# One-hots and selection tables of a graph network from 16-bit operands, tiles innermost

## Chip, cores and metric

The kernel runs on one core of a Trainium2 chip. The metric is the device time of one launch in microseconds. Before the change three runs gave 6633.16 (the median), 6645.1 and 6629.04 us.

## What is computed

Four graph layers run one after the other over x (100000 nodes, 64 features), all on the same 50000 edges (src, dst), which come sorted by dst. Each layer works on a normalized x and is added to x:

```
h = relu(layernorm(x)); x = x + L0(h)   # two graph convolutions and a gate
h = relu(layernorm(x)); x = x + L1(h)   # two graph convolutions
h = relu(layernorm(x)); x = x + L2(h)   # attention over the edges, softmax by src
h = relu(layernorm(x)); x = x + L3(h)   # four rounds: convolution, layernorm
# a convolution, with self-loops; deg counts a node's incoming edges and itself
h = x @ W
out = segment_sum(h[src] * rsqrt(deg[src]) * rsqrt(deg[dst]), dst) + b
```

## The kernel before

**Layout.** The nodes are cut into 98 blocks of 1024 (NG = 98), each of 8 groups (GB) of 128 nodes, so a block is a tile of 128 x 512 numbers (256 KB). The edges are cut into NT = 392 tiles of 128. Tensors in SBUF have four buffers (`q`, or `q % 2` for those with two).

**Stages.** After some preparation come ten passes over the 98 blocks: FIRST (the entry: layernorm, relu, scaling; it writes `table[0]` and also the selection tables), CONV_A, CONV_GATE, CONV_B, CONV_RES (the four convolutions), ATT_RES (attention), ROUND_A, ROUND_B, ROUND_C and LAST. Within a pass each engine runs its own loop over the blocks, written out by hand in `steps`: every part of the work of a block stands at an offset (`at(n, u, it, off)`), and engines meet on semaphores that count blocks. A pass can begin its gathers once the table of the pass before is stored.

**The sort and the degrees (0 to 283 us).** The attention needs the edges sorted by the group of their source, so the kernel sorts them by counting. `sort_edges` on DVE makes, for 16 tiles at a time (CH = 16, 25 chunks), `hi_hot` (L935): for every edge a row of 98 numbers in bf16, 1 at the edge's group. PE uses them as weights (L1508), against `lo_hot`, and sums counts in PSUM. ACT moves the counts to SBUF in another order (L696), DVE scans them, L954 to L957 split them in two bf16 parts. In a second phase DVE makes per chunk `hi_hot_t` (L977) and in `degree_hot` two one-hots, `near_hot` (48 wide, L941) and `node_hot` (128 wide, L943), from which PE sums the degrees (L1494); in between PE compares the groups within a tile (L1524, L1526), ACT clips the result (L702), PE sums positions (L1536, L1538), and after every 32 tiles DVE turns them into places (L963 to L969). POOL scatters the edges to their places with one indirect DMA a tile (`sort_scatter`, L655): 294 ahead of all else on its queue, 98 later in CONV_GATE. DVE then finds the start of every group's edges, `dloc` (L1043, the two edge tiles of each group, 2 x 784 numbers), checks, and sets a flag.

**The selection tables.** A group of 128 nodes takes its edges from at most two neighbouring edge tiles. For each block a table says, for every group and each of its two tiles (16 pairs, `j` or `k`), and each edge on the partitions, which of the 128 nodes the edge goes to. FIRST makes it on DVE, as bytes (L1433, 2048 per partition), and stores it (`sel_d`, 256 KB a block, sent by SP). Each of the eight passes with a convolution loads it again (SP, two blocks ahead, as soon as ACT has cast the block four before), ACT casts it from bytes to float32 (`fast_select`, L764, into `sel32` with two buffers), and PE multiplies: 16 pairs of group and tile, each with a 128 x 128 slice of `sel32` as weights (L1678), 32 instructions of a block's 40 to 48. The messages come from POOL's gathers (L640, four a block, in a ring of 16).

**What else stands around it.** In FIRST, DVE does per block `var` (L1428), the table (L1433), `rstd` (L1441, L1442) and `tnew` (L1445). ACT does `aT` (L810), `sq` (L815), `std` (L819) and eight small products into `hh` (L826). In a round, ACT does per block the cast (L764), `std` (L773), eight products (L780), `aT` (L786) and `sq` (L802), 12 instructions; in CONV_GATE 9, with two loads of activation tables; in CONV_RES and LAST 4. In CONV_A and CONV_B it does 2. SP, which issues the loads and stores of a block in a fixed order, waits in LAST for `tnew` before it issues the next loads.

The table's form and its cast before the change:

```
sel = sel_room[:, 0:S4 * GB * P].bitcast(U8).rearrange("p (a k n) -> p a k n", a=S4, n=P)
...
nc.scalar.copy(sel32[:, q % 2].rearrange("p k n -> p (k n)"), sel[:, q].rearrange("p k n -> p (k n)"))
```

## Time and profile before

| | |
|---|---|
| median of the three runs | 6633.16 us |
| the profiled execution | 6656.71 us |
| its span | 6655.0 us |
| sort, degrees, starts | 0 to 283 us |
| FIRST | 283 to 685 us |
| first gather of CONV_A | 700.2 us |
| CONV_A, CONV_GATE, CONV_B, CONV_RES | from 700 to about 3230 us |
| ATT_RES | about 3230 to 4300 us |
| ROUND_A to LAST | about 4300 to 6655 us |

The profile shows what each engine was busy with (PE is TensorE, PEld its loading of weights, DVE VectorE, ACT ScalarE, POOL GpSimd, SP the queue that issues most DMAs) and, where an engine waited, who released it. An engine's mean share over the span says little here, since the ten passes differ; the table by stage says more. Timelines give start and duration of each instruction, so overlaps of two engines can be read off. Instructions of one engine overlap by some 0.1 us where nothing keeps them apart. PEclk is the granted TensorE clock as a share of 2.4 GHz.

### The profile page before, as it was taken

How to read it: one execution, taken by the hardware profiler on the slowest of the kernel's cores; microseconds unless marked ns; L12 is line 12 of the kernel's file. 1: busy time of each engine (PE TensorE's matmuls, PEld its weight loads, DVE VectorE, ACT ScalarE, POOL GpSimd, SP SyncE). 2: the span in 40 equal slices, each digit the busy share in tenths (PEclk: the TensorE clock that was granted, in tenths of full speed). 3: DMA queues.
4: the chain of work that ended last, by engine and by line, in shares of the span. 5: the costliest groups of instructions: out<-in, count | busy, mean ns of one | idle time of the engine just before them, and what ended most of it. 6: DMA issues, size and time to landing. Idle time of an engine off the chain costs nothing.

```text
span 6655.0 us, 163917 instructions
## 1 busy us (share of the span) xinstructions
PE 5437.5 (82%) x44500; PEld 5219.2 (78%) x44501; DVE 5183.5 (78%) x8444; ACT 4113.6 (62%) x7445; POOL 4572.5 (69%) x4327
## 2 busy tenths in 40 slices
PE   5555699799997998888577778699979979996887
PEld 4344699799997997888577777689979969996887
DVE  8899355499996554999588788678868868886898
ACT  2378344499995443555244444389979979994554
POOL 2888777677644776776477777477757757776773
PEclk9777899899998999999677776699989989998999
DMA  1277566476664665887333333355645545564665
GB/s 53 89 264 264 147 178 179 139 220 217 213 205 153 178 178 150 244 244 242 101 103 104 103 101 101 101 154 169 169 130 168 168 134 162 170 171 141 197 200 173
DMA packets 668130, 1094.42 MB, mean 164 GB/s; under 512 B 137070, under 2 KB 138502, under 8 KB 667928
## 3 DMA queue, kind: packets, MB, share of 16 engines
q1 hardware_dynamic: 529944, 962.81, 43.4%
q0 software_dynamic: 137984, 129.13, 12.1%
q8 instruction: 101, 1.65, 0.1%
q14 instruction: 101, 0.83, 0.0%
HBM read 705.25 MB, written 386.18 MB: 164 GB/s over the span
## 4 chain that ended last, share of the span: by engine, by line
POOL 34%; DMA 18%; issue 16%; DVE 14%; PE 14%; ACT 2%; DVEq 1%; SPq 0%; POOLq 0%; ACTq 0%
DMA ring<-table,src_row 16%; POOL ring L640 15%; POOL ring L651 11%; PE pC L1678 10%; POOL sorted_d L655 7%; PE pB L1697 2%; DVE z L1296 2%; DVE z L1300 1%; DVE mean L1332 1%; DMA sel_room<-sel_d 1%; DVE asum L1287 1%; DVE xc L1334 1%; PE pA L1687 1%; ACT sel L764 1%; DVE xnew L1323 1%
## 5 line engine op out<-in xcount | busy, mean ns | idle before, releaser
L640 POOL DMA_INDIRECT ring<-table,src_row x3136 | 3216.2, 1026 | 1427.2 <-issue 805.3
L1678 PE MATMUL pC<-ring,sel 128*128 x25088 | 2986.9, 278 | 532.6 <-DMA ring<-table,src_row 328.7
L1678 PEld LDWEIGHTS pC<-ring,sel 128*128 128x128 f32 x25088 | 2888.6, 193 | 658.7 <-issue 641.8
L764 ACT CAST sel<-sel_room 128x2048 f32<-128x2048 uint8 x784 | 1482.7, 1891 | 449.8 <-DMA sel_room<-sel_d 246.5
L1287 DVE TENSOR_TENSOR asum<-pC,own 128x512 f32<-128x512 f32 x784 | 536.4, 684 | 658.4 <-PE pC L1678 655.8
L786 ACT COPY aT<-pA 128x512 f32<-128x512 f32 x784 | 446.2, 569 | 581.4 <-PE pA L1687 579.3
L655 POOL DMA_INDIRECT sorted_d<-kept x392 | 590.0, 1505 | 237.8 <-issue 125.9
L1296 DVE TENSOR_TENSOR z<-pB,dinv 128x512 f32<-128x512 f32 x784 | 540.0, 689 | 260.4 <-PE pB L1697 254.1
L780 ACT ACTIVATE tnew<-xc,dinv 128x64 f32<-128x64 f32 x2352 | 591.6, 334 | 1.6 <-DVE xc L1352 1.6
L651 POOL DMA_INDIRECT ring<-table,src_key x392 | 382.2, 975 | 209.2 <-issue 119.2
L802 ACT ACTIVATE sq<-xc 128x512 f32<-128x512 f32 x294 | 185.3, 630 | 518.5 <-DVE xc L1334 518.4
L1747 PEld LDWEIGHTS pC<-pay_in,sel 128*128 128x128 f32 x3136 | 471.8, 239 | 16.1 <-issue 16.1
L1747 PE MATMUL pC<-pay_in,sel 128*128 x3136 | 466.2, 321 | 13.8 <-DVE z L1370 12.6
L1687 PE MATMUL pA<-ident,asum 128*128 128x128 f32 x3136 | 476.0, 274 | 0.6 <-DVE asum L1287 0.5
L1280 DVE TENSOR_REDUCE var<-sq 128x8 f32<-128x512 f32 x686 | 466.5, 680 | 4.2 <-ACT sq L802 3.5
L651 POOL DMA_INDIRECT ring<-table,dst_key x392 | 379.7, 969 | 119.5 <-issue 119.5
L1697 PE MATMUL pB<-wcent,aT 128*128 128x128 f32 x3136 | 418.6, 277 | 20.2 <-ACT aT L786 20.2
L1697 PE MATMUL pB<-wsb,aT 128*128 128x128 f32 x3136 | 416.4, 276 | 10.9 <-DVE hh L1307 4.6
L1697 PEld LDWEIGHTS pB<-wcent,aT 128*128 128x128 f32 x3136 | 384.3, 193 | 21.7 <-ACT aT L786 21.7
L1697 PEld LDWEIGHTS pB<-wsb,aT 128*128 128x128 f32 x3136 | 382.6, 192 | 11.8 <-issue 7.2
L1687 PEld LDWEIGHTS pA<-ident,asum 128*128 128x128 f32 x3136 | 374.7, 155 | 1.4 <-DVE asum L1287 1.2
L773 ACT ACTIVATE std<-var,eps 128x8 f32<-128x8 f32 x686 | 205.6, 300 | 217.2 <-DVE var L1280 213.1
...
## 6 DMA issues: line engine op xcount, KB each, us to landing
...
sel_room<-sel_d SPq DMA_DIRECT2D x784, 256.0 KB
own<-table SPq DMA_DIRECT2D x784, 256.0 KB
xres<-xnew SPq DMA_DIRECT2D x294, 256.0 KB
xt<-xres SPq DMA_DIRECT2D x294, 256.0 KB
...
ring<-table,src_row POOLq DMA_INDIRECT x3136
...
```

The lines of the kernel that those rows point to most:

```text
L640: pool.indirect_dma_start(ring[:, (b % RB) * U + j, :], None, table[k - 1], bass.IndirectOffsetOnAxis(ap=row["src"][:, b * U + j:b * U + j ...
L651: pool.indirect_dma_start(msgs[:, b % MB, j, h * D:(h + 1) * D], None, table[CONV_RES], bass.IndirectOffsetOnAxis(ap=rows[:, b * U + j:b * ...
L655: pool.indirect_dma_start(sorted_d, bass.IndirectOffsetOnAxis(ap=posi[:, t:t + 1], axis=0), pair[:, t, :], None).then_inc(s["sorted_out"], 16)
L764: nc.scalar.copy(sel32[:, q % 2].rearrange("p k n -> p (k n)"), sel[:, q].rearrange("p k n -> p (k n)")).then_inc(s["f_sel"], 1)
L780: ins = nc.scalar.mul(tnew[:, q, j * D:(j + 1) * D], xc[:, q, j * D:(j + 1) * D], dinv[:, bass.ds(m * GB + j, 1)])
L1280: nc.vector.tensor_reduce(var[:, q, :], b3(sq[:, q % 2, :]), AX_X, ALU.add).then_inc(s["f_var"], 1)
L1287: nc.vector.tensor_tensor(asum[:, q % 2, :], pC[q % 2][:], own[:, q, :], ALU.add).then_inc(s["f_add"], 1)
L1296: link(nc.vector.tensor_tensor(zt, b3(y_bank(k, q)[:]), col(dinv, m), ALU.mult))
L1678: ins = nc.tensor.matmul(pC[q % 2][:, j * D:j * D + width], sel32[:, q % 2, 2 * j + e, :], columns[:, bass.ds(spot[2 * j + e], width)], st ...
L1687: ins = nc.tensor.transpose(pA[q % 2][:, j * P:(j + 1) * P], asum[:, q % 2, j * P:(j + 1) * P], ident[:])
L1697: ins = nc.tensor.matmul(y[:, j * P:(j + 1) * P], aT[:, q % 2, j * P:(j + 1) * P], w, start=True, stop=True)
L1747: ins = nc.tensor.matmul(sum_ps[:, j, 0:PAY], sel32[:, q8 % 2, 2 * j + e, :], pay_cols[:, bass.ds(spot[2 * j + e], PAY)], start=e == 0, st ...
```

## The change

**One-hots of the sort.** The numbers that are compared (`gk`, `lo_d`, `near_d`) are kept in bf16 (`gk_h`, `lo_h`, `near_h`), and so is a table `iota_rep` (128 numbers, each 16 times), made once. `hi_hot`, `node_hot` and `near_hot` now lie with the 16 tiles of a chunk innermost: (n, t) where it was (t, n). DVE's operands all have 16 bits and step 1 innermost. PE reads the weights and the moving operand of one tile, `[:, c % 2, :, j]`, with 16 elements (32 bytes) from one to the next.

**Selection tables.** The 128 places of a pair are split in two halves of 64. `half_at` is the place within the half, `half_weight` is 1 for the first half and 256 for the second. For each block DVE makes the one-hot `half_hot` of 64 x 16 bf16, and multiplies it with `half_weight` into words of two bytes, `sel_words`; the low byte belongs to the first half, the high byte to the second. The size of the table, its store and its loads stay as they are. ACT's cast now reads the bytes in the order (pair, half, place) from a table that lies as (place, pair, half): 32 bytes from one byte to the next. What it writes is as before.

```diff
-        sel = sel_room[:, 0:S4 * GB * P].bitcast(U8).rearrange("p (a k n) -> p a k n", a=S4, n=P)
+        sel = sel_room[:, 0:S4 * GB * P].bitcast(U8).rearrange("p (a n j h) -> p a j h n", a=S4, j=2 * GB, h=2)
...
-        lo_d, near_d = (aT[:, j, 0:NT] for j in range(2))
+        sel_words = sel_pairs.bitcast(U16).rearrange("p a (n j) -> p a n j", j=2 * GB)
+        near_d = aT[:, 0, 0:NT]
+        lo_h, near_h, gk_h = (flat2(aT).bitcast(BF16)[:, (2 + j) * NT:(3 + j) * NT] for j in range(3))
+        iota_rep = hhT[:].rearrange("p a b -> p (a b)").bitcast(BF16).rearrange("p (n t) -> p n t", t=CH)
+        half_at, half_weight = (flat2(own).bitcast(BF16)[:, j * 2 * NBLK:(j + 1) * 2 * NBLK] for j in range(2))
+        half_hot = flat2(gate).bitcast(BF16).rearrange("p (u n j) -> p u n j", u=2, j=2 * GB)
         near_base = flat2(asum)[:, 0:NT]
-        node_hot = flat2(xnew).bitcast(BF16).rearrange("p (u t n) -> p u t n", u=2, t=CH)
+        node_hot = flat2(xnew).bitcast(BF16).rearrange("p (u n t) -> p u n t", u=2, t=CH)
...
-                    nc.scalar.copy(sel32[:, q % 2].rearrange("p k n -> p (k n)"), sel[:, q].rearrange("p k n -> p (k n)")).then_inc(s["f_sel"], 1)
+                    nc.scalar.copy(sel32[:, q % 2].rearrange("p j (h n) -> p j h n", h=2), sel[:, q]).then_inc(s["f_sel"], 1)
...
-                link(nc.vector.tensor_tensor(near_d, near_d, near_base, ALU.subtract))
+                link(nc.vector.tensor_tensor(near_h, near_d, near_base, ALU.subtract))
+                link(nc.vector.tensor_copy(iota_rep, iota_b[:, 0:P].unsqueeze(2).to_broadcast([P, P, CH])))
...
-                    nc.vector.tensor_tensor(hi_hot[:, c % 2, 0:w, :], gk[:, c * CH:c * CH + w].unsqueeze(2).to_broadcast([P, w, NG]),
-                                            iota_b[:, 0:NG].unsqueeze(1).to_broadcast([P, w, NG]), ALU.is_equal).then_inc(s["h_ready"], 1)
+                    nc.vector.tensor_tensor(hi_hot[:, c % 2, :, 0:w], gk_h[:, c * CH:c * CH + w].unsqueeze(1).to_broadcast([P, NG, w]),
+                                            iota_rep[:, 0:NG, 0:w], ALU.is_equal).then_inc(s["h_ready"], 1)
...
-                    nc.vector.tensor_tensor(node_hot[:, c % 2, 0:w, :], lo_d[:, c * CH:c * CH + w].unsqueeze(2).to_broadcast([P, w, P]),
-                                            iota_b[:, 0:P].unsqueeze(1).to_broadcast([P, w, P]), ALU.is_equal).then_inc(s["h_ready"], 1)
+                    nc.vector.tensor_tensor(node_hot[:, c % 2, :, 0:w], lo_h[:, c * CH:c * CH + w].unsqueeze(1).to_broadcast([P, P, w]),
+                                            iota_rep[:, :, 0:w], ALU.is_equal).then_inc(s["h_ready"], 1)
...
             nc.vector.tensor_copy(flag[:], checks[0:1, 6:7]).then_inc(s["flag_ready"], 1)
+            by_block = dloc[:].rearrange("p k b -> p b k")
+            pairs = lambda t: t.rearrange("p (b k) -> p b k", k=2)
+            link(nc.vector.tensor_scalar(pairs(hits), by_block, float(D), None, ALU.is_ge))
+            nc.vector.tensor_scalar(half_weight, hits, 255.0, 1.0, ALU.mult, ALU.add)
+            link(nc.vector.scalar_tensor_tensor(pairs(half_at), pairs(hits), float(-D), by_block, ALU.mult, ALU.add))
...
-                    nc.vector.tensor_tensor(sel[:, q].rearrange("p (b k) n -> p k b n", k=2),
-                                            dloc[:, :, bass.ds(m * GB, GB)].unsqueeze(3).to_broadcast([P, 2, GB, P]),
-                                            iota_b[:, 0:P].unsqueeze(1).unsqueeze(1).to_broadcast([P, 2, GB, P]), ALU.is_equal).then_inc(s["sel_made"], 1)
+                    link = linker("chx", k, m, 1)
+                    link(nc.vector.tensor_tensor(half_hot[:, q % 2], half_at[:, bass.ds(m * 2 * GB, 2 * GB)].unsqueeze(1).to_broadcast([P, D, 2 * GB]),
+                                                 iota_rep[:, 0:D, :], ALU.is_equal))
+                    nc.vector.tensor_tensor(sel_words[:, q], half_hot[:, q % 2],
+                                            half_weight[:, bass.ds(m * 2 * GB, 2 * GB)].unsqueeze(1).to_broadcast([P, D, 2 * GB]), ALU.mult).then_inc(s["sel_made"], 1)
...
-                            ins = nc.tensor.matmul(pC[h][:, a - h * NBLK // 2:b - h * NBLK // 2], node_hot[:, c % 2, j, :], near_hot[:, c % 2, j, a - base:b - base],
+                            ins = nc.tensor.matmul(pC[h][:, a - h * NBLK // 2:b - h * NBLK // 2], node_hot[:, c % 2, :, j], near_hot[:, c % 2, a - base:b - base, j],
...
-                        ins = nc.tensor.matmul(COUNT_BANKS[t // 64][0:NG, t % 64 * GB:t % 64 * GB + GB], hi_hot[:, c % 2, j, :], lo_hot[:, t, :], start=True, stop=True)
+                        ins = nc.tensor.matmul(COUNT_BANKS[t // 64][0:NG, t % 64 * GB:t % 64 * GB + GB], hi_hot[:, c % 2, :, j], lo_hot[:, t, :], start=True, stop=True)
```

DVE's instructions in FIRST, in the steady part of the unrolled start, before:

```order
L1433 TENSOR_TENSOR sel_room<-dloc,iota_b 128x2x8x128 x2
L1428 TENSOR_REDUCE var<-sq 128x8
L1433 TENSOR_TENSOR sel_room<-dloc,iota_b 128x2x8x128
L1441 RECIPROCAL rstd<-std 128x8
L1442 TENSOR_TENSOR rstd<-rstd,dinv 128x8
L1445 SCALAR_TENSOR_TENSOR tnew<-pB,rstd 128x512
L1428 TENSOR_REDUCE var<-sq 128x8
L1433 TENSOR_TENSOR sel_room<-dloc,iota_b 128x2x8x128
L1441 RECIPROCAL rstd<-std 128x8
L1442 TENSOR_TENSOR rstd<-rstd,dinv 128x8
```

and now, where `gate` holds `half_hot`, `own` holds `half_at` and `half_weight`, and `hhT` holds `iota_rep`:

```order
L1448 TENSOR_TENSOR sel_room<-gate,own 128x1024
L1440 TENSOR_REDUCE var<-sq 128x8
L1446 TENSOR_TENSOR gate<-own,hhT 128x1024
L1448 TENSOR_TENSOR sel_room<-gate,own 128x1024
L1455 RECIPROCAL rstd<-std 128x8
L1456 TENSOR_TENSOR rstd<-rstd,dinv 128x8
L1459 SCALAR_TENSOR_TENSOR tnew<-pB,rstd 128x512
L1440 TENSOR_REDUCE var<-sq 128x8
L1446 TENSOR_TENSOR gate<-own,hhT 128x1024
L1448 TENSOR_TENSOR sel_room<-gate,own 128x1024
L1455 RECIPROCAL rstd<-std 128x8
L1456 TENSOR_TENSOR rstd<-rstd,dinv 128x8
L1459 SCALAR_TENSOR_TENSOR tnew<-pB,rstd 128x512
```

Where one instruction of 2048 stood between `var` and `rstd`, two of 1024 stand, and the second waits for the first. Nothing else moves in FIRST. On the other engines the instructions stand in the same order as before; only their operands differ. DVE has four instructions more outside of FIRST: the copy into `iota_rep` ahead of the sort, and three behind the flag for `half_at` and `half_weight`.

## Rows read from the trace of the kernel before

**Rows 1.** The page: busy us of each engine, share of the span, instructions.
```profile
PE 5437.5 (82%) x44500; PEld 5219.2 (78%) x44501; DVE 5183.5 (78%) x8444; ACT 4113.6 (62%) x7445; POOL 4572.5 (69%) x4327
```

**Rows 2.** The page: the chain that ended last, by line.
```profile
DMA ring<-table,src_row 16%; POOL ring L640 15%; POOL ring L651 11%; PE pC L1678 10%; POOL sorted_d L655 7%; PE pB L1697 2%; DVE z L1296 2%; DVE z L1300 1%; DVE mean L1332 1%; DMA sel_room<-sel_d 1%; DVE asum L1287 1%; DVE xc L1334 1%; PE pA L1687 1%; ACT sel L764 1%; DVE xnew L1323 1%
```

**Rows 3.** Stages: from:to, length, busy PE, PEld, DVE, ACT, POOL (instructions), PEclk, DMA share, GB/s.
```profile
150.00:200.00 50.00, 41.40 (x752) 31.24 (x750) 49.45 (x53) 25.77 (x44) 45.12 (x17) 0.86 0.28 90
283.00:685.00 402.00, 204.51 (x1176) 173.65 (x1176) 369.12 (x490) 312.53 (x1079) 333.13 (x204) 0.77 0.78 258
800.00:900.00 100.00, 98.34 (x855) 95.67 (x855) 54.03 (x79) 47.32 (x40) 76.28 (x78) 1.00 0.63 176
1290.00:2060.00 770.00, 742.88 (x6491) 726.76 (x6489) 712.74 (x1246) 702.46 (x863) 456.85 (x448) 1.00 0.66 208
2660.00:3220.00 560.00, 480.71 (x4127) 463.07 (x4125) 514.47 (x852) 289.58 (x377) 367.15 (x355) 1.00 0.79 239
4960.00:5460.00 500.00, 447.35 (x3843) 431.25 (x3841) 429.33 (x720) 453.98 (x1089) 353.81 (x335) 0.98 0.56 162
6080.00:6650.00 570.00, 477.82 (x4050) 460.71 (x4048) 516.14 (x856) 296.07 (x374) 381.23 (x348) 0.98 0.66 191
```

**Rows 4.** DVE groups by form: shapes, count | busy us, mean ns | idle before.
```profile
L943 DVE TENSOR_TENSOR xnew<-aT,iota_b 128x2048 bf16<-128x2048 f32 x24 | 54.7, 2279 | 0.0
L935 DVE TENSOR_TENSOR xnew<-h,iota_b 128x1568 bf16<-128x1568 f32 x24 | 40.9, 1782 | 0.0
L941 DVE TENSOR_TENSOR pay_in<-aT,iota_b 128x768 bf16<-128x768 f32 x24 | 22.7, 945 | 0.0
L977 DVE TENSOR_SCALAR own<-z,pcol 98x2048 bf16<-98x2048 bf16 x24 | 19.4, 808 | 0.0
L1088 DVE TENSOR_SCALAR xc<-dloc 128x1568 f32<-128x1568 f32 x1 | 1.0, 977 | 0.0
```

**Rows 5.** Timelines in the sort: start, duration, engine, line, shapes, count.
```profile
30.58 20.50 DVE L935 TENSOR_TENSOR xnew<-h,iota_b 128x1568 bf16<-128x1568 f32 x12
34.12 1.41 PEld L1508 LDWEIGHTS pC<-xc,xnew 128*98 128x98 bf16 x16 [0.30 <-DVE xnew L935]
...
139.00 0.69 PEld L1494 LDWEIGHTS pC<-pay_in,xnew 128*128 128x128 bf16 x16
```

**Rows 6.** Groups by form, ACT and DVE: contiguous operands, and those with a step.
```profile
L764 ACT CAST sel<-sel_room 128x2048 f32<-128x2048 uint8 x784 | 1482.7, 1891 | 449.8 <-DMA sel_room<-sel_d 246.5 <-PE pC L1678 203.2
L786 ACT COPY aT<-pA 128x512 f32<-128x512 f32 x784 | 446.2, 569 | 581.4 <-PE pA L1687 579.3 <-issue 2.1
L696 ACT COPY sel<-pC 98x512 f32<-98x512 f32 x2 | 2.2, 1084 | 42.7 <-PE pC L1508 42.7
...
L957 DVE CAST sel_room<-ring 98x3136 bf16<-98x3136 int32 x1 | 3.0, 2961 | 0.0
L954 DVE TENSOR_SCALAR sel<-ring 98x3136 int32<-98x3136 int32 x1 | 1.8, 1795 | 0.0
L1102 DVE CAST h<-hhT 98x512 f32<-98x512 int32 x1 | 0.4, 406 | 0.0
```

**Rows 7.** Waits in LAST (6080 to 6650): total us, times, longest.
```profile
PE pC L1678 <- ACT sel L764: 69.0, 69, 2.6
```

**Rows 8.** Timelines of DVE and POOL in FIRST and at its end.
```profile
292.16 0.69 DVE L1428 TENSOR_REDUCE var<-sq 128x8 f32<-128x512 f32 x1 [3.97 <-ACT sq L815]
...
403.38 2.28 DVE L1433 TENSOR_TENSOR sel_room<-dloc,iota_b 128x2048 uint8<-128x2048 f32 x1
...
675.80 0.69 DVE L1445 SCALAR_TENSOR_TENSOR tnew<-pB,rstd 128x512 f32<-128x512 f32 x1
...
404.12 2.38 POOL L655 DMA_INDIRECT sorted_d<-kept  x1 [0.30 <-issue]
...
698.91 0.96 POOL L655 DMA_INDIRECT sorted_d<-kept  x1 [0.31 <-issue]
700.18 0.98 POOL L640 DMA_INDIRECT ring<-table,src_row  x1 [0.30 <-issue]
```

More of the change, by code:

```diff
@@ L12 @@
 U8 = mybir.dt.uint8
+U16 = mybir.dt.uint16
 P = 128
@@ L203, in gnn_kernel @@
         group_lay = hh[0:TP, 2, :].bitcast(BF16)[:, 0:512]
-        hi_hot = flat2(xnew).bitcast(BF16)[:, 0:2 * CH * NG].rearrange("p (u t g) -> p u t g", u=2, t=CH)
+        hi_hot = flat2(xnew).bitcast(BF16)[:, 0:2 * CH * NG].rearrange("p (u g t) -> p u g t", u=2, t=CH)
         lo_hot = flat2(xc).bitcast(BF16)[:, 0:NT * GB].rearrange("p (t s) -> p t s", s=GB)
@@ L912, in sort_edges @@
                 link(nc.vector.tensor_scalar(bits[:, 0, :], bits[:, 0, :], 10, None, ALU.logical_shift_right))
-                nc.vector.tensor_copy(gk, bits[:, 0, :])
+                nc.vector.tensor_copy(gk_h, bits[:, 0, :])
                 link(nc.vector.tensor_copy(sk, bits[:, 1, :]))
@@ L916, in sort_edges @@
                 link(nc.vector.tensor_scalar(bits[:, 1, :], key["dst"][:], 7, None, ALU.logical_shift_right))
-                nc.vector.tensor_copy(lo_d, bits[:, 0, :])
+                nc.vector.tensor_copy(lo_h, bits[:, 0, :])
                 link(nc.vector.tensor_copy(near_d, bits[:, 1, :]))
-                link(nc.vector.tensor_tensor(near_d, near_d, near_base, ALU.subtract))
+                link(nc.vector.tensor_tensor(near_h, near_d, near_base, ALU.subtract))
+                link(nc.vector.tensor_copy(iota_rep, iota_b[:, 0:P].unsqueeze(2).to_broadcast([P, P, CH])))
                 dve.wait_ge(s["srow_in"], 16)
@@ L940, in degree_hot @@
                     dve.wait_ge(s["h_used"], NCH + max(c - 1, 0))
-                    nc.vector.tensor_tensor(near_hot[:, c % 2, 0:w, :], near_d[:, c * CH:c * CH + w].unsqueeze(2).to_broadcast([P, w, NEAR]),
-                                            iota_b[:, 0:NEAR].unsqueeze(1).to_broadcast([P, w, NEAR]), ALU.is_equal)
-                    nc.vector.tensor_tensor(node_hot[:, c % 2, 0:w, :], lo_d[:, c * CH:c * CH + w].unsqueeze(2).to_broadcast([P, w, P]),
-                                            iota_b[:, 0:P].unsqueeze(1).to_broadcast([P, w, P]), ALU.is_equal).then_inc(s["h_ready"], 1)
+                    nc.vector.tensor_tensor(near_hot[:, c % 2, :, 0:w], near_h[:, c * CH:c * CH + w].unsqueeze(1).to_broadcast([P, NEAR, w]),
+                                            iota_rep[:, 0:NEAR, 0:w], ALU.is_equal)
+                    nc.vector.tensor_tensor(node_hot[:, c % 2, :, 0:w], lo_h[:, c * CH:c * CH + w].unsqueeze(1).to_broadcast([P, P, w]),
+                                            iota_rep[:, :, 0:w], ALU.is_equal).then_inc(s["h_ready"], 1)
                 nc.vector.memset(counts[:, 0:1], 0.0)
@@ L1267, in _ @@
             Z_LINKS = {CONV_A: 2, CONV_B: 2, CONV_GATE: 2, CONV_RES: 2, ATT_RES: 2, ROUND_A: 1, ROUND_B: 1, ROUND_C: 1, LAST: 1}
-            X_LINKS = {k: 2 if k == CONV_GATE else 1 for k in LN_RELU[1:]}
+            X_LINKS = {k: 2 if k == CONV_GATE else 1 for k in LN_RELU}
             N_LINKS = {k: 2 for k in LN_RELU} | {CONV_RES: 1} | {k: 3 for k in ROUNDS} | {LAST: 4}
```

4 lines of the change are left out of this document (2 added, 2 removed).

## The prediction

> **What bounds the kernel now.** I read the page's busy shares first [rows 1]: PE 82%, DVE 78%, POOL 69%, ACT 62%. No engine bounds the whole program, so I took the chain by line [rows 2]: gathers (L640), edge gathers (L651), the product with the selection tables (L1678) and 7% of scatters (L655). Then I took the table by stage [rows 3], because a price counts only in a stage that waits for it. In the sort (0 to 283 us) DVE is busy 49.45 of 50 us. In FIRST (283 to 685) DVE has 369 of 402 us, ACT 313, and the DMA share is 0.78. In CONV_GATE ACT has 702 of 770 us, in the rounds 454 of 500, in CONV_RES and LAST only about half. The span is 6655.0 us, the profiled execution 6656.7, the median of the runs 6633.2; I work out differences on the first two and put them on the median.
>
> **The sort's one-hots.** Before, L935 (1568 elements) takes 1782 ns, L941 (768) 945, L943 (2048) 2279 [rows 4]: one element a cycle. Afterwards all three operands have 16 bits and stride 1 innermost. The trace has no two-operand instruction of that kind. Its bounds are no gain at all and the rate of L1088, which does 1568 elements in 977 ns, two a cycle [rows 4]. I take the second: 0.98, 0.56 and 1.22 us. By the Trainium skill ("VectorE: DVE Perf Modes", the perf-mode tier table), tensor_tensor runs doubled on bf16 and single on fp32, 1224 against 2293 ns at 2048 elements; that is the same sum.
>
> But PE stands right behind. In the count phase a chunk of 16 tiles costs PE 1.41 us of weight loads and DVE 20.50/12 = 1.71 us [rows 5]. So 25 chunks give back 25 x (1.71 - 1.50) = 5 us, not 20. In the second phase PE is busy 41.4 of 50 us [rows 3], so of its 115 us (99.5 to 214.8 on DVE's timeline) at most 17% goes; I take 12. That holds only if PE reads its operands as fast as now, and it doesn't read them as now: `hi_hot[:, c % 2, :, j]` and `node_hot[:, c % 2, :, j]` step 16 elements, 32 bytes, from one weight column to the next.
>
> **What a stepped read costs** decides this change, since ACT gets one too. L770 (now L764) reads its bytes as (j, h, n) out of (n, j, h): 32 bytes from one to the next, 2048 times. Before, they lie side by side and take 1891 ns, of which 185 are fixed (2048 at 1.2 a ns are 1707) [rows 6]. Two rows have a large step. ACT's L696 writes 512 elements 1568 bytes apart in 1084 ns; the same copy without the step takes 569 (L786): (1084 - 142)/512 = 1.84 ns, 2.2 cycles an element. DVE's L957 reads 3136 words 1568 bytes apart in 2961 ns where L954 takes 1795: 1.71 times as long without the fixed 157 ns. A step of 8 bytes, in L1102, costs nothing (406 ns for 512). So a read that finds a new place each time is slower, on both engines that show one; neither row is ACT reading SBUF. For L764 the bounds are 1.89 us (ACT's reads free; less is excluded, the elements are as many and already go one a cycle), 3.10 by DVE's factor and 3.94 by ACT's write. I take 2 cycles an element, between the two: 2048 x 1.67 + 185 = 3.60 us, +1.71 us, 784 times.
>
> The Trainium skill ("Advanced Engine Details and Errata", SBUF Cachelines) speaks against this change: lines of 16 bytes, full rate only with at least two accesses to a line. By it a step of 8 bytes is free and one of 32 is not, and the trace agrees where it has a row. For a size, "GPSIMD Engine Reference" (Performance pitfalls for Q7 kernels) gives 2.9 against 1.9 cycles for GpSimd. Carried over to ACT that is an estimate of 2.8 us for the cast and of about 6850 us for the kernel.
>
> **Where the dearer cast shows.** Blocks are counted by ACT's instructions.
> - Rounds A to C: 1089/12 = 90.75 blocks in 500 us, 5.51 us each, of them ACT 454/90.75 = 5.00. Add 1.71, and 0.15 for the gaps that stay between its instructions (my choice): 6.86. The waits that ACT has now go away, since it is the last. +1.35 x 98 x 3 = +397 us.
> - CONV_GATE: 863/9 = 95.9 blocks in 770 us, 8.03 each, ACT 7.33. 7.33 + 1.71 + 0.15 = 9.19: +1.16 x 98 = +114 us.
> - CONV_RES and LAST: 377/4 and 374/4 blocks, 5.94 and 6.10 us, ACT 3.1, so ACT has room. But PE waits there for the cast: 69.0 us in 69 waits in LAST [rows 7]. The load of a table is issued behind the previous block's output, is cast and then multiplied, two blocks ahead. The cast is thus in a ring that closes once in three blocks: +1.71/3 x 98 x 2 = +112 us; nothing if the ring has slack.
> - CONV_A and CONV_B: PE is busy 98.3 of 100 us with 855/40 = 21.4 blocks, 4.68 us each, and ACT 47.3 [rows 3]; the two buffers of `sel32` leave a whole block for the cast: nothing. If ACT's cast went over 4.5 us, this cover would be gone.
> - ATT_RES makes its tables on DVE: untouched.
>
> **The sort with stepped reads.** With 2 cycles a column, the count phase's 1.41 becomes about 2.9 us a chunk: 25 x 1.2 = +30. In the second phase 16 loads in 0.69 us [rows 5] become 1.4: 25 x 0.7 = +18 against the 17 to 20 us that DVE sets free, so -2. The copy that makes `iota_rep` adds 2. Sum +30 us; with free reads -15.
>
> **FIRST.** The table took 2.28 us of DVE a block; two products of 1024 take about 0.7 each, +0.04 for the link: 0.86 us less, of a block of 3.92. ACT stops this at 313/98 = 3.19, the DMA share of 0.78 at 3.1/0.9. I take 3.4: -51 us. The three instructions for `half_at` and `half_weight` (1568 elements each, some 4.6 us) lie beside the wait of 3.97 us in which FIRST's first blocks fill [rows 8].
>
> POOL must be looked at too. A scatter takes 0.96 us, but 2.38 when it starts under the table's instruction [rows 8]: 404.12 to 406.50, while DVE reads two SBUF operands from 403.38 to 405.66; 0.84 us after that it ends. So POOL gets two scatters done per block, 294 in all, and it is the last: DVE's last table is written at 676.5, POOL's last scatter ends at 699.9 and the first gather starts at 700.2, where FIRST's stores would have let it start some 9 us after DVE, near 685 (my guess). Afterwards DVE holds that read for 1.4 us in two pieces. Blocks are shorter, but at two to two and a half scatters in each, and some 15 more of them before FIRST (shorter holds in the sort), POOL ends with FIRST or ahead of it: the tail of 15 us goes. Should POOL keep its two in 3.9 us, FIRST's 51 us would be lost.
>
> **Sum:** +30 - 51 - 15 + 397 + 114 + 112 = +587 us; 6633 + 587 = 7220. With a cast of 3.10 us: rounds +0.85 x 294 = 250, CONV_GATE 65, the rings 79, the rest -36: 6990. With 3.94: 497 + 147 + 134 - 36: 7375. This case's own range is 6950 to 7390.
>
> **The rivals.**
> 1. *ACT and PE read with a step of 32 bytes as fast as now.* Then -15 - 51 - 15 = -81: 6552. For it: 1-byte elements ask little of a port, ACT isn't shown reading with a step, and DVE's row is less than twice as slow. Against it: both rows that step are slower. It decides below a cast of about 2.3 us: ACT has 5.51 - 5.00 - 0.15 = 0.36 us to spare in a round's block, the rings take 24 us of the 36 won, and 0.1 us more on ACT takes the rest.
> 2. *A small surcharge*, the cast at 2.2 to 2.4 us, PE's reads dear: gain and loss cancel, 6600 to 6680. For it: ACT may keep several reads on their way at once. Against it: no row shows a surcharge so small.
> 3. *The 16-bit operands double nothing.* Two instructions of 1024 take 1.22 us each, 2.45 for 2.28, FIRST +17 us where I had -51, and the tail stays; with free reads 6650, with dear ones 7300. Against it: L1088 and L977 (2048 in 808 ns) [rows 4] show that DVE has faster rates, for one operand.
>
> **Chances.** Dear cast (with or without doubling) 0.65, at 7220; free reads 0.28; small surcharge or no doubling with free reads 0.07. A measurement tells 0.3%, 20 us, from no change. Faster 0.29, same 0.06, slower 0.65. The likeliest case has no 8 in 10, so the range reaches to the free reads: 6540 to 7380.
>
> **What would show it.** In the profile afterwards L770 at 3.6 us (wrong at 1.9); L942 at 0.98, L950 at 1.22 and the two of FIRST near 0.7 us each; weight loads of the count phase at 2.9 us per 16; ACT over 95% busy in the rounds at 6.9 us a block, and CONV_A at 4.7 as before; the first gather at 660 to 670 us (near 620 with free reads). The prediction is wrong if L770 keeps its 1.9 us, whatever else happens, or if the rounds' blocks stay at 5.5 us beside a dear cast.

## The result, and the profile after

The changed kernel takes 7403.2 us (median of 4 runs, 7396.4 to 7426.9), the kernel before 6639.1: ratio 1.115, 95% interval 1.113 to 1.117, so 11.5% slower. The profiled execution has a span of 7425.2 us against 6655.0, +770 us. Forecast were 7220 us and +587; the range ended at 7380. Busy time by engine and the chain by line, as [rows 1] and [rows 2] show them for the kernel before:

```profile
PE 5636.3 (76%) x44500; PEld 5423.1 (73%) x44501; DVE 5135.4 (69%) x8546; ACT 5660.5 (76%) x7445; POOL 4414.5 (59%) x4327
...
PE pC L1692 18%; POOL ring L657 10%; ACT sel L770 10%; ACT tnew L786 6%; POOL ring L646 5%; DMA ring<-table,src_row 4%; PE pB L1711 4%; ACT sq L808 2%; PE pA L1701 2%; DMA sel_room<-sel_d 2%; ACT aT L792 2%; PE pB L1729 1%; ACTq L786 1%; ACT std L779 1%; DVE z L1308 1%
```

ACT has 1547 us more than before, and its cast (L770, formerly L764), 1% of the chain in [rows 2], is 10% of it now. The stages, as in [rows 3]; the columns are from:to, length, busy PE, PEld, DVE, ACT, POOL, then PEclk, DMA share, GB/s:

```profile
150.00:250.00 100.00, 99.30 (x1300) 80.79 (x1299) 58.84 (x93) 44.44 (x76) 83.55 (x55) 0.70 0.23 76
336.00:660.00 324.00, 164.95 (x1172) 140.85 (x1172) 280.38 (x588) 309.42 (x1077) 191.34 (x183) 0.95 0.94 315
800.00:900.00 100.00, 98.37 (x857) 95.78 (x856) 53.29 (x77) 85.72 (x41) 76.53 (x78) 1.00 0.63 178
1300.00:2100.00 800.00, 664.69 (x5813) 648.92 (x5814) 642.52 (x1114) 794.99 (x772) 424.05 (x411) 1.00 0.58 182
2760.00:3460.00 700.00, 531.84 (x4012) 520.14 (x4013) 497.96 (x819) 473.76 (x367) 374.61 (x346) 0.89 0.62 187
5200.00:5800.00 600.00, 433.13 (x3592) 417.49 (x3590) 408.53 (x653) 567.26 (x976) 353.00 (x345) 0.94 0.43 127
6760.00:7400.00 640.00, 508.62 (x3993) 492.48 (x3994) 498.26 (x817) 470.90 (x364) 358.90 (x345) 0.92 0.58 166
```

Read down ACT: in CONV_GATE (fourth row) it has 795 of 800 us and in the rounds (sixth) 567 of 600; it sets the pace there. In CONV_A (third) it has 86 of 100 instead of 47, and the number of instructions that PE gets through is unchanged. In CONV_RES and LAST no engine is near 100%, and PEclk has dropped to 0.89 and 0.92 from 1.00 and 0.98: no busy share explains these two. In the sort (first row) DVE has room now and PE has none. The groups behind that, ACT's cast, DVE's instructions, PE's two stepped weight loads and the product that reads its moving operand with the same step:

```profile
L770 ACT CAST sel<-sel_room 128x2048 f32<-128x2048 uint8 x784 | 3110.7, 3969 | 303.7 <-PE pC L1692 156.9 <-DMA sel_room<-sel_d 146.4
...
L1448 DVE TENSOR_TENSOR sel_room<-gate,own 128x1024 uint16<-128x1024 bf16 x98 | 67.9, 693 | 12.5 <-DVE gate L1446 0.2
L1446 DVE TENSOR_TENSOR gate<-own,hhT 128x1024 bf16<-128x1024 bf16 x98 | 66.9, 682 | 1.3 <-issue 1.3
L1508 PEld LDWEIGHTS pC<-pay_in,xnew 128*128 128x128 bf16 x412 | 37.7, 153 | 0.3 <-issue 0.3
L1508 PE MATMUL pC<-pay_in,xnew 128*128 128x48 bf16 x352 | 38.0, 278 | 0.0
L950 DVE TENSOR_TENSOR xnew<-aT,hhT 128x2048 bf16<-128x2048 bf16 x24 | 29.2, 1218 | 0.0
L1522 PEld LDWEIGHTS pC<-xc,xnew 128*98 128x98 bf16 x128 | 23.5, 280 | 32.7 <-DVE xnew L942 32.7
L942 DVE TENSOR_TENSOR xnew<-aT,hhT 128x1568 bf16<-128x1568 bf16 x24 | 23.3, 976 | 43.2 <-PE pC L1522 15.9 <-PE pD L1522 15.6 <-PE pB L1522 11.7
L948 DVE TENSOR_TENSOR pay_in<-aT,hhT 128x768 bf16<-128x768 bf16 x24 | 13.2, 549 | 0.0
```

DVE does what the change is for: 2279 ns became 1218, 1782 became 976, 945 became 549 [rows 4]. But L942 now waits 43 us for PE, whose loads of the counts take 280 ns (198 before) and of the degrees 153 ns (100 before). The degrees' products, which read `near_hot` with the same step, take 278 ns (190 before). ACT's cast went from 1891 ns [rows 6] to 3969.

The places where the time went, in us. "To the first gather" is the start of CONV_A's first gather on POOL's timeline; a stage runs from the first to the last sum of its 98 blocks on DVE's timeline (L1287, now L1299). The experiments are in the same measure:

| kernel | to the first gather | CONV_GATE | CONV_RES | rounds A to C | LAST | median, us |
|---|---|---|---|---|---|---|
| before | 700.2 | 764.5 | 571.0 | 1565.8 | 579.6 | 6639.1 |
| the change | 660.4 | 892.2 | 735.9 | 1988.1 | 673.5 | 7403.2 |
| e1, cast in memory order | 654.3 | 764.0 | 571.3 | 1557.8 | 572.7 | 6599.6 |
| e2, sort alone | 724.6 | 764.2 | 570.8 | 1538.8 | 573.8 | 6663.9 |
| e3, tables alone | 613.0 | 892.0 | 726.4 | 1988.5 | 664.0 | 7375.1 |
| e4, two innermost | 575.6 | 764.3 | 572.6 | 1557.5 | 572.9 | 6507.2 |
| e7, plain cast twice | 699.4 | 868.7 | 659.6 | 1924.3 | 652.9 | 7307.6 |
| e8, PE busy before the wait | 657.6 | 892.3 | 667.1 | 1988.5 | 671.6 | 7349.4 |
| e9, degrees by two | 617.2 | 892.5 | 736.4 | 1990.7 | 668.5 | 7387.9 |
| e10, in LAST too | 652.9 | 892.0 | 666.9 | 1986.9 | 637.7 | 7317.8 |

CONV_A, CONV_B (497 to 504 us in all of them) and ATT_RES don't move. -40 + 128 + 165 + 422 + 94 = +769 of the 770 us. A round with a cast of 1.9 us lasts either 505 to 508 or 520 to 527 us, and executions differ in which, so differences under 20 us in the rounds or in a median mean nothing here. Where the work is the same, the first gather varies too, from 652.9 to 660.4 us (the change, e1, e8, e10), and so do CONV_RES, 726 to 736, and LAST, 664 to 674 (the change, e3, e9).

### The profile page after: what moved, and what is told of

Same layout as the page of the kernel before. It is cut to its first block, busy times and chain, and to the rows that moved or that the text cites. A ratio compares the mean times of both kernels' runs of the same rounds, so it can differ in the third digit from the quotient of the medians.

```text
span 7425.2 us, 164278 instructions
## 1 busy us (share of the span) xinstructions
PE 5636.3 (76%) x44500; PEld 5423.1 (73%) x44501; DVE 5135.4 (69%) x8546; ACT 5660.5 (76%) x7445; POOL 4414.5 (59%) x4327
## 4 chain that ended last, share of the span: by engine, by line
PE 29%; ACT 22%; issue 17%; POOL 15%; DVE 8%; DMA 6%; ACTq 2%; DVEq 0%; SPq 0%; POOLq 0%
PE pC L1692 18%; POOL ring L657 10%; ACT sel L770 10%; ACT tnew L786 6%; POOL ring L646 5%; DMA ring<-table,src_row 4%; PE pB L1711 4%; ACT sq L808 2%; PE pA L1701 2%; DMA sel_room<-sel_d 2%; ACT aT L792 2%; PE pB L1729 1%; ACTq L786 1%; ACT std L779 1%; DVE z L1308 1%
## 5 line engine op out<-in xcount | busy, mean ns | idle before, releaser
L1692 PE MATMUL pC<-ring,sel 128*128 x25088 | 3161.6, 288 | 1147.5 <-ACT sel L770 798.9
L1692 PEld LDWEIGHTS pC<-ring,sel 128*128 128x128 f32 x25088 | 3061.8, 203 | 1275.9 <-issue 1262.7
L770 ACT CAST sel<-sel_room 128x2048 f32<-128x2048 uint8 x784 | 3110.7, 3969 | 303.7 <-PE pC L1692 156.9
L1299 DVE TENSOR_TENSOR asum<-pC,own 128x512 f32<-128x512 f32 x784 | 539.8, 689 | 942.1 <-PE pC L1692 941.0
L786 ACT ACTIVATE tnew<-xc,dinv 128x64 f32<-128x64 f32 x2352 | 616.5, 426 | 1.6 <-DVE xc L1364 1.6
L792 ACT COPY aT<-pA 128x512 f32<-128x512 f32 x784 | 474.8, 606 | 177.0 <-PE pA L1701 176.7
L661 POOL DMA_INDIRECT sorted_d<-kept x392 | 446.3, 1139 | 269.9 <-DVE kept L976 142.5
L808 ACT ACTIVATE sq<-z 128x512 f32<-128x512 f32 x392 | 273.9, 699 | 69.6 <-DVE z L1310 69.4
```

The source lines that it names most:

```text
L770: nc.scalar.copy(sel32[:, q % 2].rearrange("p j (h n) -> p j h n", h=2), sel[:, q]).then_inc(s["f_sel"], 1)
L786: ins = nc.scalar.mul(tnew[:, q, j * D:(j + 1) * D], xc[:, q, j * D:(j + 1) * D], dinv[:, bass.ds(m * GB + j, 1)])
L792: nc.scalar.copy(aT[:, q % 2, :], pA[q % 2][:]).then_inc(s["f_evac"], 1)
L808: nc.scalar.activation(sq[:, q % 2, :], (z if k in ROUNDS else xc)[:, q, :], ACT.Square).then_inc(s["f_sq"], 1)
L1299: nc.vector.tensor_tensor(asum[:, q % 2, :], pC[q % 2][:], own[:, q, :], ALU.add).then_inc(s["f_add"], 1)
L1692: ins = nc.tensor.matmul(pC[q % 2][:, j * D:j * D + width], sel32[:, q % 2, 2 * j + e, :], columns[:, bass.ds(spot[2 * j + e], width)], st ...
```

## Whose time it is: the step alone, and the two parts apart

**e1** keeps the whole change and lets the cast read the bytes as they lie. The permutation is left out, so the tables are scrambled:

```
- nc.scalar.copy(sel32[:, q % 2].rearrange("p j (h n) -> p j h n", h=2), sel[:, q]).then_inc(s["f_sel"], 1)
+ nc.scalar.copy(sel32[:, q % 2].rearrange("p k n -> p (k n)"), sel_pairs[:, q].bitcast(U8)).then_inc(s["f_sel"], 1)
```

> The changed kernel with one edit: ScalarE's cast of the selection tables reads the 2048 bytes of a table in the order in which they lie, instead of one byte every 32. What is left out: the permutation, so that the tables that TensorE gets are scrambled; every instruction, transfer and wait is otherwise the changed kernel's. Theory (the stepped read is the whole cost of the tables on the far side): the cast takes 1.89 us again instead of 3.97, the four kinds of stages that grew (the second convolution +128, the fourth +164, the three rounds +424, the last stage +97) fall back to their lengths of before, the TensorE clock in them returns to 0.98 or more, and the time is 7403 - 812 = 6591 us, within 25. Rival (the cast is slow because of something that stands beside it: the two-byte words' transfers, GpSimd's gathers, VectorE's new instructions): the cast stays above 3 us and the time above 7100.

Measured: 6599.6 us, ratio to before 0.992 (0.989 to 0.995), as the theory has it. Every stage behind the first gather is back at its old length. The cast's group:

```profile
L770 ACT CAST sel<-sel_room 128x2048 f32<-128x2048 uint8 x784 | 1482.7, 1892 | 429.7 <-DMA sel_room<-sel_d 235.7 <-PE pC L1692 194.0
```

All of the +809 us behind the first gather hangs on the order of one read.

**e2** and **e3** are the kernel before with one half of the change's diff each.

> The kernel before with the sort's part of the change alone (one-hots and degrees with 16 tiles innermost), selection tables as before. Theory: TensorE's weight loads with a step of 32 bytes are what costs; count phase 147.7 us to the first scatter (117.1 before) and a second phase that TensorE bounds (5.8 us a chunk of 16 tiles), so the first selection table begins 52 us later than before: 6639 + 52 = 6691, within 8. Rival, as forecast: the second phase costs nothing and only the count phase's 30 us stay: 6669. Rival 2: the sort's part is slow only beside the tables' part (the reuse of the gate's and the convolution's rooms): 6639 within 6.

> The kernel before with the tables' part of the change alone (words of two bytes made by two instructions, stepped cast), the sort as before. Theory (the parts add up): 7403 - 52 = 7351 us, within 15; the first table to the last 314 us at 3.24 us a block, the cast 3.97 us, and the same stage lengths as the whole change. Rival (the parts interact, because a later start of the tables hides GpSimd's tail of scatters): FIRST gains less than the 92 us that it gained with the late start, since GpSimd's gathers then wait for its own scatters, and the time is 7380 or more.

e3: 7375.1 us, ratio 1.109 (1.106 to 1.113). That lies between the two expectations, 9 us above the theory's upper end (7366) and 5 below the rival's 7380, so the median doesn't decide. The first gather does: at 613.0 us it is 87 earlier than before, where 92 had been expected. e2: 6663.9 us, ratio 1.002 (1.000 to 1.004), where the theory had 6691 within 8, and the first gather 24 us later instead of 52. The first table is 43 us late (326.8 us for 283.7; the other part's preparations cost some 5 more, as e3's 289.2 shows). What hid half of it is on POOL's timeline of e2:

```profile
704.67 0.96 POOL L661 DMA_INDIRECT sorted_d<-kept  x1 [0.30 <-issue]
724.62 0.98 POOL L646 DMA_INDIRECT ring<-table,src_row  x1 [18.99 <-DMA table<-tnew]
```

The first gather waits for two trains, FIRST's blocks (with their stores) and POOL's scatters. Before, the scatters came last, 699.9 [rows 8]; in e2 they end 19 us ahead of the stores, because 105 of the 294 were issued before the first table (79 before), in the longer sort. The median is near the 6669 us of the forecast's own account, but not for its reason: the second phase did cost more, and POOL's scatters hid it. So the sort's 43 us cost 24 in e2, and 47 in the whole change (660.4 against e3's 613.0; 40 with e10's 652.9), where the scatters are long done. The medians of the change and of e3 are only 28 us apart, within what executions vary.

## How far a step may go

**e4** keeps 16-bit operands everywhere, but lays only two tables or tiles innermost, in blocks of [node][2], so that ACT's and PE's reads step 4 bytes. The tables' part of it, with JW = 2 (the sort's is alike, with `lo_h` and `near_h`):

```
+ sel_words = sel_pairs.bitcast(U16).rearrange("p a (i n l) -> p a i n l", i=2 * GB // JW, l=JW)
...
+ shape = [P, 2 * GB // JW, D, JW]
+ cut = lambda t: t[:, bass.ds(m * 2 * GB, 2 * GB)].rearrange("p (i l) -> p i l", l=JW).unsqueeze(2).to_broadcast(shape)
+ link(nc.vector.tensor_tensor(half_hot[:, q % 2], cut(half_at), iota_w.unsqueeze(1).to_broadcast(shape), ALU.is_equal))
+ nc.vector.tensor_tensor(sel_words[:, q], half_hot[:, q % 2], cut(half_weight), ALU.mult).then_inc(s["sel_made"], 1)
```

> The changed kernel with the same 16-bit operands, but only two tables (or two tiles of the sort) innermost: within a pair the words alternate, the pairs stand apart. ScalarE's cast then steps 4 bytes and TensorE's weights 4 bytes, VectorE's operands still have step 1 in their innermost run, of 2 elements. Nothing of the computation changes. Theory A (the price of a step comes from how far apart the elements lie, 32 bytes being the dear case): cast below 2.2 us, a chunk's 16 weight loads below 0.9 us, selection tables 3.2 to 3.4 us a block, total 6639 - 92 + (0 to -30 for the sort) = 6520 to 6560. Theory B (any step other than 1 costs the same): cast 3.97 us, weight loads 1.5 us, total 7400 as the whole change. Theory C (VectorE's double rate is lost with inner runs of 2): the tables cost 3.9 us a block or more and the total is 6640 or above even with a cast of 1.9 us.

**e5** and **e6** are the same with 4 and 8 innermost, steps of 8 and 16 bytes.

> As the kernel with two tables or tiles innermost, but four: ScalarE's cast and TensorE's weights step 8 bytes, VectorE's inner runs have 4 elements. Theory (the price follows the distance of the elements, and 4 bytes cost nothing: cast 1.89 us, a degree weight load 97 ns against 153 at 32 bytes): a threshold lies somewhere between 4 and 32 bytes. If 8 bytes are below it, cast 1.89 us and total about 6507. If the price grows in proportion from 4 to 32 bytes, the cast takes 1.89 + 2.08 * 4/28 = 2.2 us, hidden or nearly so, and the total is 6510 to 6580.

> Eight tables or tiles innermost: steps of 16 bytes. With a threshold at or below 16 bytes the cast takes 3.97 us and the total is about 7320 to 7400; with one above 16, 1.89 us and about 6507; in proportion, 1.89 + 2.08 * 12/28 = 2.8 us and 6600 to 6900. The weight loads should go the same way as the cast if both have the same cause.

Measured: e4 6507.2 us, ratio 0.978 (0.975 to 0.980), faster than both kernels and 13 us below theory A's range; e5 6539.4, 0.983 (0.980 to 0.987); e6 7374.1, 1.109 (1.105 to 1.113). e5 and e6 have two executions each. e5 lies between its two expectations (cast 2.09 us for 1.89 or 2.2), and e6 refutes a price in proportion to the step (3.99 us for 2.8). Cast and degree weight loads of e4, e5 and e6, in that order:

```profile
L774 ACT CAST sel<-sel_room 128x2048 f32<-128x2048 uint8 x784 | 1483.0, 1892 | 431.5 <-DMA sel_room<-sel_d 244.5 <-PE pC L1697 187.0
L1513 PEld LDWEIGHTS pC<-pay_in,xnew 128*128 128x128 bf16 x412 | 12.4, 97 | 0.4 <-issue 0.4
```

```profile
L774 ACT CAST sel<-sel_room 128x2048 f32<-128x2048 uint8 x784 | 1639.0, 2091 | 435.0 <-DMA sel_room<-sel_d 247.9 <-PE pC L1697 187.1
L1513 PEld LDWEIGHTS pC<-pay_in,xnew 128*128 128x128 bf16 x412 | 19.9, 118 | 0.4 <-issue 0.4
```

```profile
L774 ACT CAST sel<-sel_room 128x2048 f32<-128x2048 uint8 x784 | 3128.1, 3991 | 323.8 <-DMA sel_room<-sel_d 172.6 <-PE pC L1697 151.1
L1513 PEld LDWEIGHTS pC<-pay_in,xnew 128*128 128x128 bf16 x412 | 36.6, 150 | 0.2 <-issue 0.2
```

Steps of 1 and 4 bytes cost the cast the same, 8 bytes 0.20 us more, 16 bytes the full price, 32 bytes (3969 ns) nothing beyond that. So it isn't the distance as such, nor the number of the read's dimensions, which e4 has in common with the change: the price is there once each read touches a new 16 bytes. That fits the line of the Trainium skill ("Advanced Engine Details and Errata", SBUF Cachelines): 16 bytes, at least two accesses to each. The trace agrees, but for a tenth at 8 bytes, where two accesses share a line. PE's degree loads don't follow it as closely: at 8 bytes they already show 21 of the 56 ns that they gain up to 32. DVE lost nothing with inner runs of two: 1.21 to 1.22 us for 128x2048.

**e11** and **e12** add e4's two halves to the kernel before, one at a time.

> The kernel before with the tables' part alone, laid by two (cast stepping 4 bytes), the sort as before. If the parts are what the traces so far say: the first stage gains 87 us (first gather at 613 us instead of 700), nothing else moves, total 6647 - 87 = 6560, within 12. Rival: GpSimd's gathers, which start earlier, collide with something and give a part back: 6590 or more.

> The kernel before with the sort's part alone, laid by two tiles. The whole by two has its first scatter 11 us and its first table 31 us earlier than before. With the tables made as before, GpSimd's sort scatters (each about 2.3 us beside VectorE's 2.3 us table instructions) end the first stage's preparation, so that the gain is only what GpSimd starts earlier: first gather at 680 to 690 instead of 700, total 6627 to 6640 against 6647. Rival: the whole 31 us stay: 6616 or less.

e11: 6545.0 us, 0.987 (0.984 to 0.989), 3 us below the 6560 within 12 that were expected, first gather at 608.7 for 613; its rival (6590 or more) fell. e12: 6605.0 us, 0.995 (0.993 to 0.997), first gather at 664.0, 36 us earlier than before: my expectation (680 to 690) fell and the rival held. POOL's timeline of e12 shows why:

```profile
662.71 0.96 POOL L663 DMA_INDIRECT sorted_d<-kept  x1 [0.31 <-issue]
663.97 0.98 POOL L648 DMA_INDIRECT ring<-table,src_row  x1 [0.30 <-issue]
```

The scatters still come last, but they moved along with the sort: FIRST begins 34 us earlier with 213 of them left (215 before), at the same pace. The train whose length counts starts where FIRST starts.

## What a longer cast costs where ACT isn't full

**e7** is the kernel before with each plain cast made twice, no step anywhere; the first of the two writes 16-bit numbers into a room that nobody reads.

```
+ nc.scalar.copy(again[:, q % 2], sel[:, q].rearrange("p k n -> p (k n)"))
  nc.scalar.copy(sel32[:, q % 2].rearrange("p k n -> p (k n)"), sel[:, q].rearrange("p k n -> p (k n)")).then_inc(s["f_sel"], 1)
```

> The kernel before, with each cast of a selection table made twice in a row, both reading their bytes in order: the first into a room that nobody reads, the second as before. Nothing is left out. ScalarE is then busy for 3.78 us a table (the stepped cast is 3.97), and there is no stepped read anywhere. Theory (what the stepped cast costs is ScalarE's time alone): the stages grow as under the whole change, each by 0.9 of it: second convolution +115 (128), fourth +148 (164), each round +130 (141), last stage +87 (97), first and third convolution and attention 0; the TensorE groups that follow a long wait for the cast in the fourth convolution take 5.2 us instead of 3.78; total 6647 + 0.9 * 812 = 7378, within 50. Rival (the stepped read also slows others by the way it uses memory: TensorE's weights, VectorE): the stages grow by much less than that, the fourth convolution by less than 80, and the total is below 7300.

Measured: 7307.6 us, ratio 1.100 (1.096 to 1.103), 20 us below the range expected (7328 to 7428), and above the rival's 7300. On ACT's timelines the next instruction starts 3.59 us after the first of the two casts, and 3.80 to 3.87 us after a stepped one: 0.21 to 0.28 apart. In the rounds and in CONV_GATE the growth per block is 1.22 and 1.06 us here, 1.44 and 1.30 under the change: 0.22 and 0.24 apart, the difference of the casts. There it is ACT's time and nothing else. But CONV_RES grew by 89 us where 148 were expected, and the long product groups that were expected behind its waits are missing: the theory lacked something. The change's own timeline of PE in CONV_RES has it (start, us, engine, line, operation, count, idle before):

```profile
3006.97 5.20 PE L1692 MATMUL pC<-ring,sel 128*128 x32 [3.79 <-ACT sel L770]
3012.01 0.61 PE L1701 MATMUL pA<-ident,asum 128*128 128x128 f32 x4
3012.45 1.06 PE L1711 MATMUL pB<-wsb,aT 128*128 128x128 f32 x8
3013.48 3.78 PE L1692 MATMUL pC<-ring,sel 128*128 x32
...
3022.23 5.41 PE L1692 MATMUL pC<-ring,sel 128*128 x32 [3.63 <-ACT sel L770]
```

and the same places of e7:

```profile
3007.60 3.78 PE L1680 MATMUL pC<-ring,sel 128*128 x32 [2.85 <-ACT sel L766]
...
3013.07 3.78 PE L1680 MATMUL pC<-ring,sel 128*128 x32 [0.35 <-DMA ring<-table,src_row]
...
3021.22 3.78 PE L1680 MATMUL pC<-ring,sel 128*128 x32 [3.03 <-ACT sel L766]
```

Under the change every second group of 32 products takes 5.2 to 5.4 us instead of 3.78, and it is the one behind a wait of mostly 3.6 to 3.8 us. The clock, in short stretches of the change's trace (columns as above; the eighth number is PEclk):

```profile
3003.20:3006.90 3.70, 0.00 (x0) 0.00 (x0) 3.60 (x7) 3.70 (x2) 2.88 (x3) 0.96 0.89 285
3007.00:3009.00 2.00, 2.00 (x9) 2.00 (x10) 1.75 (x5) 1.45 (x4) 1.54 (x2) 0.50 0.74 179
3009.00:3011.00 2.00, 2.00 (x16) 2.00 (x15) 0.56 (x1) 2.00 (x1) 0.00 (x0) 0.75 1.08 338
3013.50:3017.00 3.50, 3.50 (x33) 3.50 (x33) 2.91 (x5) 0.00 (x0) 2.71 (x3) 1.00 0.11 20
```

PE stands still for 3.7 us, and then works at 0.50 of full speed, 1.2 GHz of 2.4, before the clock is granted again: 9 products in 2 us at first, then 16. In e7 the waits were shorter, 2.9 to 3.0 us here, and only 5 of 98 groups were slow (over 4.5 us; 47 under the change).

What the wait hangs on is in the change's chain (start, us, what), with `sq` added from ACT's timeline:

```profile
3002.40 0.63 ACT L808 ACTIVATE sq<-xc 128x512 f32<-128x512 f32 x1 [4.35 <-DVE xc L1346]
...
3002.94 3.91 ACT sel L770
3006.97 5.20 PE pC L1692 x32
3012.62 0.91 PE pB L1711 x8
3013.67 0.70 DVE z L1308
3014.39 0.70 DVE z L1312
3015.31 0.70 DVE xnew L1337
3016.04 0.70 DVE mean L1344
3016.85 0.70 DVE xc L1346
3018.11 3.90 ACT sel L770
```

In CONV_RES ACT makes `sq` and then the next cast, and `sq` waits for DVE's `xc`, which comes behind the products that the last cast served. One turn of this ring takes 15.2 us for two blocks (11.9 before), and no load of a table is in it. In LAST a load is: there `sel_room<-sel_d` takes 22.9% of the chain from 7000 to 7060 us, once in three blocks.

**e8** tests the clock by work for PE ahead of the wait, in the whole change; **e10** adds 8 such transposes in each slot of LAST:

```
+ if k == CONV_RES and q % 2 == 0:
+     for j in range(16):
+         nc.tensor.transpose(pD[0][:, j % HB * P:(j % HB + 1) * P], ident[:], ident[:])
  after(pe, "f_sel", k, m)
```

> The whole change, with 16 transposes of the identity (into a PSUM room that is free there) ahead of TensorE's wait for the cast in the fourth convolution, for the even slots alone: there TensorE stands still for 3.8 us in every second block and its following group takes 5.2 to 5.4 us at the lower clock. Extra work, nothing left out, the other stages untouched. Theory (half of the fourth convolution's growth beyond the cast is TensorE's clock, which falls while it waits): the group takes 3.8 to 4.1 us, the ring falls from 15.3 to about 13.9 us for two blocks, and the stage from 750 to about 685 us although TensorE does 1.8 us more in each second block; total 7403 - 65 = 7338. Rival (the groups are long for another reason, such as the weights or the ring's rows not being there): the group stays at 5.2 us and the stage at 750 or more, total 7400 or more.

> As the kernel with transposes ahead of the wait in the fourth convolution's even slots, and 8 transposes (0.9 us) ahead of the wait in each slot of the last stage as well. Theory (the last stage, too, grew by more than the cast because the group behind its longest wait, one in three, falls to the lower clock and takes 5.1 to 6.3 us instead of 3.8): the last stage falls from 689 us by 20 to 50, and the fourth convolution stands at 686 as before; total 7350 - 35 = 7315. Rival (the last stage is bound by its transfers and the cast alone): it stays at 689 or grows by up to 30 us, total 7350 to 7380.

e8: 7349.4 us, CONV_RES 667.1 us, 69 less with more to do, every group at 3.78 us, and PEclk 1.00 over the stage. PE's timeline, then the stage by windows:

```profile
3007.51 1.96 PE L1687 MATMUL pD<-ident 128*128 128x128 f32 x16
3010.81 3.78 PE L1695 MATMUL pC<-ring,sel 128*128 x32 [1.34 <-ACT sel L770]
```

```profile
2760.00:3400.00 640.00, 560.47 (x4780) 532.88 (x4780) 505.45 (x833) 472.02 (x371) 371.44 (x345) 1.00 0.67 205
```

e10: 7317.8 us, CONV_RES 666.9, LAST 637.7 (36 less; expected 20 to 50), one slow group left of 25, the stage's first. So the growth of CONV_RES splits into 96 us of cast and 69 of clock, that of LAST into 58 and 36; each figure holds to some 10 us, by which these stages vary. The first part is 96/49 = 1.96 us for two blocks in CONV_RES, the cast's surplus once; in LAST it is 58/33 = 1.8 us for three. In the rounds under the change 11 to 13 of 98 groups are slow as well, behind waits of 1.8 to 1.9 us and not counting each round's first, and PEclk is 0.94, but ACT is last there: in e7, where only the first group of each round is slow, a round is shorter by no more than the casts' difference. Most groups behind such waits in the rounds are at full speed, and so are 43 of 48 in CONV_RES of e7 behind waits that are longer: the length of one wait alone doesn't tell whether the clock falls.

## Which phase of the sort pays

**e9** is the change with the degrees' one-hots laid by two tiles, the counts' as in the change.

> The whole change, but with the one-hots of the degrees alone laid by two tiles (TensorE's weights step 4 bytes there), the one-hots of the counts with 16 tiles innermost as in the change. Nothing is left out. Theory (the second phase of the sort is bound by TensorE because of the stepped weights of the degrees, 153 ns against 100): first sort scatter at 148 us as under the change; from it to the first selection table 170 to 174 us (188 under the change, 167 before), VectorE's chunk no longer waits for TensorE, weight loads of the degrees 97 ns, and total 7403 - 16 = 7387 or the same within what a measurement can tell. Rival (TensorE bounds the phase because its clock is lower after the stretched count phase, not because of the step): the interval stays at 185 to 190 us.

The first scatter is at 146.5 us, the first table at 293.0: 146.5 us between them, where the change has 187.8, the kernel before 166.6, and 170 to 174 were expected. The degree phase had more in it than I credited: with the step gone DVE's doubling is worth 20 us, net of some 4 for the tables' preparations, and the stepped reads cost these and 21 more. The edit takes the step out of both operands of the product, so it doesn't part the weight load (153 ns to 98) from the product (278 ns to 184). PE and DVE in the same stretch of e9, against the first row of the change's stages above (PE 99.30, DVE 58.84 of 100):

```profile
150.00:250.00 100.00, 71.28 (x1389) 52.61 (x1386) 92.54 (x136) 49.49 (x83) 84.46 (x52) 0.86 0.24 73
```

The clock, 0.70 under the change, is 0.86 here. How much of the 41 us is the lower clock, e10 tells, whose sort is the change's and whose clock was 0.84 in this stretch:

```profile
150.00:250.00 100.00, 98.87 (x1378) 80.37 (x1376) 63.26 (x100) 47.20 (x80) 83.54 (x55) 0.84 0.25 77
```

It has 181.9 us from the first scatter to the first table, 6 less than the change and 35 more than e9. So most of the 41 us are the stepped reads, and some 6 the clock. First gather 617.2 us, 43 earlier than under the change; the median, 7387.9 us (ratio 1.114, 1.111 to 1.116), is 15 lower.

## Why the prediction was wrong

Slower was the likelier side (0.65), for the reason given, the stepped read. The size was 183 us short, and 7403 lies 23 us outside the range; 147 of the 183 are the terms of CONV_RES and LAST. By its own terms:

| term | predicted | measured |
|---|---|---|
| cast | 3.60 us (3.10 to 3.94) | 3.97 us (2.0 more to the next start) |
| sort | +30 | +52 (335.5 for 283.7) |
| FIRST | -51, 3.4 us a block | -71, 3.2 us a block |
| POOL's tail | -15 | about -21, the rest of the -40 at the first gather |
| rounds | +397 | +422 |
| CONV_GATE | +114 | +128 |
| CONV_RES | +56 | +165 |
| LAST | +56 | +94 |
| CONV_A, CONV_B, ATT_RES | 0 | 0 |

- **The rings are the step that failed.** 112 us stood for both stages, 259 came. In CONV_RES the path was wrong: I had the cast behind a table's load, in a ring that closes once in three blocks, as it does in LAST (58 us against 56). In CONV_RES it stands behind `sq` on ACT, in a ring without a load that closes once in two (96 us). The kernel before had the same ring: its `sq` waits 267.0 us for `xc` between 2660 and 3220 us, in 94 waits. And the clock was no term at all: I priced PE's wait as idle time, while under the change 47 of CONV_RES's 98 product groups and 25 of LAST's (1 and 5 before) began at half the clock behind their waits. 69 + 36 = 105 us, shown by e8 and e10. [Rows 3] had PEclk 1.00 in CONV_RES, but 0.98 in LAST: four of the five slow groups of LAST before the change stand behind waits of 1.8 to 2.6 us.
- **The cast** was undersized by 0.37 us. "2 cycles an element" was a choice between two rows; the one of ACT itself, 1.84 ns an element [rows 6], gave 3.94 and a sum of 7375 us. The row of the same engine was the better guide, though it has a write where this is a read; that it came within 0.03 us is one case. In the rounds and CONV_GATE the 0.3 us that lacked cost only 0.09 and 0.14 a block, as ACT had more to spare there than I took: 0.58 us a block of a round by e7 (1.80 more of cast, 1.22 of block) for my 0.36, the 0.15 for gaps among it, which didn't stay. The estimate of 2.8 us from the Trainium skill ("GPSIMD Engine Reference", Performance pitfalls for Q7 kernels) was further off: another engine's ratio, 1.5, where ACT's is 2.1.
- **The sort** came as forecast in its first phase (first scatter at 147.7 us for 117.1, +31 for +30) and missed in the second. I set 18 us of dearer loads against 17 to 20 us freed on DVE. Measured are +21 us from first scatter to first table, of which e3 puts some 4 on the table's preparations (I had those hidden). The term had the weight loads alone. The product's other operand steps as well, 278 ns for 190, and PE has 99 of 100 us there. The clock, 0.66 between 150 and 200 us for 0.86 before, is a smaller part (e10).
- **FIRST** gained more than forecast, bound by ACT (309 of 324 us) and the DMA share of 0.94 as said; so the front of the program came out at -40 us for a forecast of -36 by luck: the sort's miss of +22 us against FIRST's -20 and the tail's -6.
- **The rivals.** Free stepped reads: wrong for 16 and 32 bytes. What free reads would have given is shown nearly by e4, 6507 us for the rival's 6552. The small surcharge: the cast shows one at 8 bytes (2.09 us), not at 32. No doubling: DVE's rows refute it.
